# Starting the passage between the first two stages inside the first stage's last group

**Profiler page.** One profiled execution on the slowest core, in us unless ns is written; L12 is line 12 of the kernel. 1 busy time (PEld: TensorE's weight loads), 2 busy tenths in 40 slices (PEclk: granted clock), 3 DMA queues, 4 the chain that ended last, 5 costly groups with the idle time before them and its releaser, 6 DMA issues.

```text
span 2182.3 us, 42616 instructions
## 1 busy us (share of the span) xinstructions
PE 2067.8 (95%) x9416; PEld 1622.4 (74%) x9417; DVE 1326.3 (61%) x3179; ACT 791.8 (36%) x1493; POOL 799.3 (37%) x622
## 2 busy tenths in 40 slices
PE   7999999999979999975999999999999999999997
PEld 4888878888846666653888888887778778888885
DVE  7655555555368888873656565656555455565654
ACT  3444434444345666651222222222222222222222
POOL 5676646676415666651111111111111111111111
PEclk9999999999989999997999999999999999999998
DMA  8766555656535776777855568558765965865544
GB/s 275 260 194 207 179 196 169 208 169 206 191 118 200 257 259 243 254 274 232 207 124 132 123 166 204 130 127 242 199 151 127 289 168 128 236 135 125 130 109 79
DMA packets 293833, 404.89 MB, mean 186 GB/s; under 512 B 50648, under 2 KB 188888, under 8 KB 285920
## 3 DMA queue, kind: packets, MB, share of 16 engines
q1 hardware_dynamic: 166016, 258.78, 37.4%
q0 software_dynamic: 30096, 72.12, 16.1%
q10 hardware_dynamic: 97488, 71.77, 10.4%
HBM read 210.57 MB, written 191.98 MB: 184 GB/s over the span
## 4 chain that ended last, share of the span: by engine, by line
PE 49%; DMA 3%; issue 1%; SPq 1%; DVE 1%; ACTq 0%; ACT 0%; POOL 0%; DVEq 0%; POOLq 0%
PE bank L1805 49%; DMA act_rows<-hact 1%; DMA arow<-act_rows 0%; DMA wbuf<-expert_split 0%; DMA out_rows<-orow,cur_tok 0%; ACTq L1067 0%; SPq L567 0%; DMA expert_rows<-rows,dest 0%; DVE x_t_lo L1651 0%; ACT x_t_hi L1049 0%; DVE orow L1710 0%; DVE gbr L1707 0%; DMA meta<-expert_rows 0%; POOL out_rows L792 0%; ACT gb L1089 0%
## 5 line engine op out<-in xcount | busy, mean ns | idle before, releaser
L1805 PE MATMUL bank<-wbuf,x_t_hi 128*128 x2168 | 685.4, 397 | 30.7 <-DVE x_t_lo L1651 27.6
L792 POOL DMA_INDIRECT out_rows<-orow,cur_tok x135 | 209.0, 1548 | 974.3 <-DVE orow L1710 784.7
L1805 PEld LDWEIGHTS bank<-wbuf,x_t_hi 128*128 128x128 f32 x2168 | 412.0, 190 | 129.0 <-issue 32.5
L1805 PE MATMUL bank<-wbuf,x_t_lo 128*128 x1084 | 430.1, 397 | 0.0
L1805 PE MATMUL bank<-wbuf,act_t_hi 128*128 x1072 | 341.3, 400 | 13.1 <-DVE act_t_lo L1668 8.9
L1657 DVE TENSOR_TENSOR hact<-bank,gact 128x512 f32<-128x512 f32 x135 | 93.3, 691 | 375.4 <-PE bank L1805 358.1
L1805 PEld LDWEIGHTS bank<-wbuf,act_t_hi 128*128 128x128 f32 x1072 | 204.1, 191 | 63.5 <-issue 16.0
L1805 PEld LDWEIGHTS bank<-wbuf,x_t_lo 128*128 128x128 f32 x1084 | 205.8, 190 | 48.2
L1805 PE MATMUL bank<-wbuf,act_t_lo 128*128 x536 | 214.0, 399 | 0.0
L1049 ACT ACTIVATE x_t_hi<-bank 128x512 fp32r<-128x512 f32 x135 | 80.8, 599 | 292.3 <-PE bank L1805 280.2
L1073 ACT ACTIVATE act_t_hi<-bank 128x512 fp32r<-128x512 f32 x132 | 79.0, 598 | 289.3 <-DMA arow<-act_rows 219.5
(11 more groups left out here) (230 smaller groups left out, 3842.5 us busy)
## 6 DMA issues: line engine op xcount, KB each, us to landing
wbuf<-expert_split SPq DMA_DIRECT2D x24, 1536.0 KB
act_rows<-hact ACTq DMA_DIRECT2D x135, 256.0 KB
xrow<-expert_rows SPq DMA_DIRECT2D x538, 64.0 KB
arow<-act_rows ACTq DMA_DIRECT2D x536, 64.0 KB
expert_split<-split_hi SPq DMA_DIRECT2D x32, 768.0 KB, 3.4
expert_split<-split_lo SPq DMA_DIRECT2D x32, 768.0 KB, 5.9
q_rows<-qf SPq DMA_DIRECT2D x16, 1024.0 KB, 6.7
qb<-q_rows SPq DMA_DIRECT2D x16, 1024.0 KB
```

The costliest lines, as they stand in the source:

```text
L792: pool.indirect_dma_start(out=out, out_offset=bass.IndirectOffsetOnAxis(cur_tok[at][:, 0:1], 0), in_=orow[at % 2][:, :], in_offset=None, c ...
L1805: last = mm(dst, stationary(a, f), moving(b, f), start=(first and k == 0), stop=(k == parts * n - 1))
```

**Starting point.**

- time, median of 3 runs: 2166.83 us (2162.35 to 2172.56)
- profiled execution: its time, its span: 2184.38 us, 2182.3 us
- busy over the span: TensorE, VectorE, ScalarE, GpSimd: 95%, 61%, 36%, 37%
- last zk product of stage one ends: about 597.6 us from the span's start
- first projection of stage two starts: 619.54 us

**Task.**

```python
mod = (_silu(L0_c) @ L0_wmod).reshape(L0_c.shape[0], 6, 1, -1)
sa, ca, ga, sb, cb, gb = (mod[:, 0], ..., mod[:, 5])
h = _layernorm(x, axis=-1) * (1 + ca) + sa
# attention: 16 heads of 32
qkv = (h @ w_qkv.T).reshape(B, N, 3, C)
q, k = relu(q), relu(k)
vk = jnp.einsum('bhen,bhdn->bhed', v_pad, k)      # v_pad: v with a row of ones
out = jnp.einsum('bhed,bhdn->bhen', vk, q)
out = out[:, :, :-1] / (out[:, :, -1:] + EPS)
x = x + ga * (out @ w_proj.T + b_proj)
h = _layernorm(x, axis=-1) * (1 + cb) + sb
x = x + gb * ffn(h)                               # router, top 2 of 8 experts
```

**Modification.** In the last group of stage one TensorE now runs, between its last two zk products, `first_values`: the four `project_sums` of entry 0 and the denominators of group 0. The loads of q and x for group 0 are issued inside that group, ahead of its last expert store and of its q store, and those of group 1 right behind it, ahead of `phase1_over`. The other engines' shares of that work wait for single events in place of `phase1_over`, which moves behind the divides of group 0. The addition of the last zk (`add_zk`) moves behind them too. The denominators of group 0 go to bank 0, and its four spreads to banks 1, 2, 3 and 0, so that no spread waits for a divide; the denominators of group 1 are made after the first projection. The diff, without its context and its smaller moves:

```diff
+    def den_bank(g):
+        return D_B if g else Y_B[0]
+    def spread_bank(g, j):
+        return RB_B[j % 2] if g else bank[(j + 1) % HG]
...
 # SyncE, group1 (load_q and load_x are now defined ahead of it)
             if last:
+                sp.wait_ge(s_k, TPG * NG)
+                load_q(0, 0)
                 store_expert(g, 1)
+                load_x(0, 0)
...
+        load_q(1, 1)
+        sp.wait_ge(s_zlo, TPG * NG)
+        sp.wait_ge(s_T, TPG * NG)
+        load_x(1, 1)
         phase1_over(sp)
-        load_q(0, 0)
-        load_x(0, 0)
-        load_q(1, 1)
-        load_x(1, 1)
...
 # GpSimd: den_eps, ln_eps and less_sel ahead of phase1_over
-        phase1_over(pool)
+        pool.wait_ge(s_hlo, TPG * NG)
+        pool.wait_ge(s_q, FC * (NG - 1))
...
 # ScalarE
-        phase1_over(act)
...
+                if b == 0:
+                    act.wait_ge(s_zk, TPG * (NG - 1) + a + 1)
                 act.activation(kvp[0][:, b, a, :], kvp_f[b][a], ACT.Copy).then_inc(s_mhi, 1)
...
-            aden.did(act.activation(rec0[:, :], D_B[:, :], ACT.Ln, bias=den_eps[:, 0:1]))
+            aden.did(act.activation(rec0[:, :], den_bank(g)[:, :], ACT.Ln, bias=den_eps[:, 0:1]))
...
+        act.wait_ge(s_hlo, TPG * NG)
+        act.wait_ge(s_q, FC * NG)
+        act.wait_ge(s_gab, B)
...
-        kvp_hi(0, range(HG))
+        kvp_hi(0, range(HG - 1))
         den_out(0)
-        on_hi(0, 0, 0)
-        on_hi(0, 0, 1)
+        kvp_hi(0, (HG - 1,))
+        for j in range(HG):
+            on_hi(0, 0, j)
+        phase1_over(act)
+        sa_sums(1, H2_B[0], h2t)
         den_out(1)
-        on_hi(0, 0, 2)
-        on_hi(0, 0, 3)
-        sa_sums(1, H2_B[0], h2t)
...
 # VectorE
-                if t == TPG - 1:
+                if t == TPG - 1 and more:
                     add_zk(g)
...
-        phase1_over(dve)
...
+            if b == 0:
+                dve.wait_ge(s_klo, TPG * NG)
+                dve.wait_ge(s_ksum1, TPG * NG)
             tt(kvp_f[b][a], M_B[b][a][:, :], modbc[:, b, 0, :], ALU.mult).then_inc(s_mf, 1)
...
         for a in range(HG):
             kvp_of(0, a)
-        kvp_lo(0)
+        kvp_lo(0, range(HG - 1))
         recip(0)
...
         divide(0, 0, 3)
+        kvp_lo(0, (HG - 1,))
         low_on(2)
         low_on(3)
+        phase1_over(dve)
+        dve.wait_ge(s_free, 2)
+        add_zk(NG - 1)
         keep_ksums(1, H2_B[1])
         hk_of(1, h2t)
...
 # TensorE
+        def first_values(g):
+            pe.wait_ge(s_vp, 32)
+            pe.wait_ge(s_qe, FC * (g + 1))
+            pe.wait_ge(s_ke, TPG * (g + 1))
+            for a in range(HG):
+                project_sums(0, a)
+            denominators(0, 0)
...
                 zk_product(g, 2)
+                first_values(g)
                 zk_product(g, 3)
                 return
...
-        phase1_over(pe)
...
+            if g == 0:
+                pe.wait_ge(s_mf, HG)
+            else:
+                at_least(pe, s_on, HG * g + j - 1)
+            if g == 1 and j == 0:
+                pe.wait_ge(s_zka, NG)
...
-        for a in range(HG):
-            project_sums(0, a)
-        pe.wait_ge(s_zka, NG)
-        denominators(0, 0)
-        pe.wait_ge(s_mf, HG)
-        key_sums(1, H2_B[0], H2_B[1])
-        denominators(1, 1)
         for j in range(HG):
             spread(0, j)
+        phase1_over(pe)
+        pe.wait_ge(s_on, HG - 1)
+        key_sums(1, H2_B[0], H2_B[1])
...
             project(g, par, 0)
+            if g == 0:
+                denominators(1, 1)
```

More of the change, by code:

```diff
@@ L473, in _, with load_q, load_x @@
         sp.dma_start(pes_bc[:, :], pes.partition_broadcast(P)).then_inc(s_const, 16)
+        def load_q(g, par):
+            wait_apart(sp, s_q2, 16 * g)
+            wait_apart(sp, s_on, HG * (g - 1))
+            sp.dma_start(qb[par][:, :, :].rearrange("p f t -> p (f t)"), qd[bass.ds(g * P, P), :]).then_inc(s_q2, 16)
+        def load_x(g, par):
+            wait_apart(sp, s_x2, 16 * g)
+            sp.dma_start(xb[par][:, :, :], group_rows(x, g)).then_inc(s_x2, 16)
         def group1(g, par, b):
@@ L731, in _ @@
         run_groups1(pool, group1, between=mod_rows)
+        pool.wait_ge(s_hlo, TPG * NG)
+        pool.wait_ge(s_q, FC * (NG - 1))
+        pool.memset(den_eps[:, :], DEN_EPS).then_inc(s_sel, 1)
+        pool.memset(ln_eps[:, :], LN_EPS).then_inc(s_sel, 1)
+        pool.memset(less_sel[:, :], 0.0).then_inc(s_sel, 1)
+        spread_from = less_sel[:, :].rearrange("p (a n) -> p a n", n=HEAD)
+        for j in range(NBLK):
+            pool.wait_ge(s_sel, 3 + j)
+            pool.affine_select(out=spread_from, in_=spread_from, compare_op=ALU.not_equal, fill=-1.0, base=-j * BLK,
+                               pattern=[[-COPIES, P // HEAD], [0, HEAD]], channel_multiplier=1).then_inc(s_sel, 1)
         phase1_over(pool)
@@ L736, in _ @@
             pool.memset(rows[i][:, :, C:], 0.0).then_inc(s_free, 1)
-        pool.memset(den_eps[:, :], DEN_EPS).then_inc(s_sel, 1)
-        pool.memset(ln_eps[:, :], LN_EPS).then_inc(s_sel, 1)
-        pool.memset(less_sel[:, :], 0.0).then_inc(s_sel, 1)
         pool.memset(padrow[:, :], 0.0).then_inc(s_padi, 1)
@@ L747, in low_on @@
             pool.tensor_tensor(on[par][1][:, j, :], onf[j][:, :], f32(on[par][0][:, j, :]), ALU.subtract).then_inc(s_onlo, 1)
[L750 to L754, removed]
         def number_rows(g, par):
@@ L1283, in _ @@
         run_groups1(dve, group1)
-        phase1_over(dve)
-        dve.wait_ge(s_const, 16 * 5)
         rst = Steps(dve, s_dene, 1)
@@ L1293, in recip @@
             dve.wait_ge(s_rec0, g + 1)
-            rst.did(stt(den[:, :], D_B[:, :], DEN_EPS, rec0[:, :], ALU.add, ALU.mult))
+            rst.did(stt(den[:, :], den_bank(g)[:, :], DEN_EPS, rec0[:, :], ALU.add, ALU.mult))
             rst.settle()
@@ L1303, in divide, with kvp_lo @@
             at_least(dve, s_onlo, HG * (g - 1) + j + 1)
-            tt(onf[j][:, :], RB_B[j % 2][:, :], qb[par][:, j, :], ALU.mult).then_inc(s_on, 1)
+            tt(onf[j][:, :], spread_bank(g, j)[:, :], qb[par][:, j, :], ALU.mult).then_inc(s_on, 1)
         def kvp_of(b, a):
             dve.wait_ge(s_mp, HG * b + a + 1)
+            if b == 0:
+                dve.wait_ge(s_klo, TPG * NG)
+                dve.wait_ge(s_ksum1, TPG * NG)
             tt(kvp_f[b][a], M_B[b][a][:, :], modbc[:, b, 0, :], ALU.mult).then_inc(s_mf, 1)
-        def kvp_lo(b):
-            for a in range(HG):
+        def kvp_lo(b, parts=range(HG)):
+            for a in parts:
                 dve.wait_ge(s_mhi, HG * b + a + 1)
@@ L1559, in group2 @@
             turn.end(0 if router else ROUTE_STEPS)
-        dve.wait_ge(s_free, 2)
         dve.wait_ge(s_bias, 2)
         tt(bias_r[P // 2:, :, :], gab[P // 2:, :, :], f32(bias_r[P // 2:, :, :]), ALU.subtract).then_inc(s_bias, 1)
+        dve.wait_ge(s_const, 16 * 5)
         tt(rw[:, :, :], rw[:, :, :], rscale[:, :].unsqueeze(2).to_broadcast([P, FC, BLK]), ALU.mult).then_inc(s_prep, 1)
@@ L1861, in values_keys, with denominators, project_sums @@
             last.then_inc(s_kvt, 1)
+        def denominators(g, par):
+            pe.wait_ge(s_q2, 16 * (g + 1))
+            pe.wait_ge(s_prep, 3 if batch_of(g) else 1)
+            if g == 0:
+                pe.wait_ge(s_mf, 1)
+            else:
+                at_least(pe, s_zka, NG if g == 1 else 0)
+                at_least(pe, s_dene, g)
+                at_least(pe, s_lgt, g - 2)
+            for f in range(FC):
+                last = mm(den_bank(g)[f * BLK:(f + 1) * BLK, :], ksums[:, batch_of(g), f, :], qb[par][:, f, :], start=True, stop=True)
+            last.then_inc(s_den, 1)
+        def project_sums(b, a):
+            pe.wait_ge(s_kvm, b + 1)
+            if b:
+                pe.wait_ge(s_mf, HG * b + a // 3)
+            mm(M_B[b][a][:, :], kv[:, b, a * P:(a + 1) * P], wproj_f[:, a, :], start=True, stop=True).then_inc(s_mp, 1)
+        def first_values(g):
[5 more added lines that the diff above has]
+            denominators(0, 0)
         def group1(g, par, b):
@@ L1923, in spread @@
                 pe.wait_ge(s_sel, 3 + NBLK)
-            at_least(pe, s_on, HG * g + j - 1)
-            heads = slice(j * BLK, (j + 1) * BLK)
[L1926 to L1935, removed]
-            project_sums(0, a)
-        pe.wait_ge(s_zka, NG)
-        denominators(0, 0)
-        pe.wait_ge(s_mf, HG)
-        key_sums(1, H2_B[0], H2_B[1])
-        denominators(1, 1)
+            if g == 0:
+                pe.wait_ge(s_mf, HG)
+            else:
+                at_least(pe, s_on, HG * g + j - 1)
+            if g == 1 and j == 0:
+                pe.wait_ge(s_zka, NG)
+            heads = slice(j * BLK, (j + 1) * BLK)
+            mm(spread_bank(g, j)[:, :], less_sel[heads, :], rec[heads, :], start=True, stop=True).then_inc(s_rb, 1)
         for j in range(HG):
             spread(0, j)
+        phase1_over(pe)
+        pe.wait_ge(s_on, HG - 1)
+        key_sums(1, H2_B[0], H2_B[1])
         def rank(g):
```

(1 more changed line is left out.)

**Forecast.** The prediction took a chain of latencies to bound the kernel where the change acts. An earlier first projection (9.5 us), 1.1 given back and perhaps 2.2 from the clock summed to 8.4 to 10.6 saved of 2166.8: 2157.5 us, range 2150 to 2164.

**Effect.** Run time stayed within half a per cent, down by 0.42%.

The kernel takes 2159.89 us after the change (median of 10 runs, 2153.29 to 2166.56) against 2168.89 us before (median of 10 runs, 2161.23 to 2174.22). The ratio is 0.9958, with a 95% interval of 0.9945 to 0.9972: 9.0 us less, and between 6 and 12 by the interval.

What follows compares the result with a forecast made beforehand.

Steps and rivals of the forecast that it cites:

- A chain of latencies, with little work and much waiting: Between stage one's last product (597.6 us) and the first projection (619.54): 22 us with little TensorE work and much waiting.
- 3.3 us stall for group 1's q: Before the first projection: group 1's denominators waited 3.29 us for q's load, group 0's spreads behind them; called the longest stall.
- The first projection 9.5 us earlier: Start of stage two: with the last zk product covering most of the latency chain, the projection starts near 610, not 619.54.
- The denominators of group 1 give 1.1 back: Behind the first projection: group 1's denominators, moved there, give back about 1.1 us of the gain.
- The clock stays up: First projection: at full clock 3.0 us instead of 5.2, saving 2.2 more if TensorE's shorter gaps allow; two chances in three.
- Little comes back: After the divides: zk's addition and scaling occupy VectorE for 6 us, but TensorE has two projections and the values to run.
- The other side: Last group: crowded loads and stores delay the q store, TensorE stalls, clock stays down, residuals slip; 2170 us. Slower by over 0.5%: 0.05.

**Why the prediction was right, and which of its steps were not.**

**The time.** The forecast was 2157.5 us with a range of 2150 to 2164, and "within 0.5%" as the likeliest outcome; the kernel took 2159.89 us, 9.0 less than before (ratio 0.9958, interval 0.9945 to 0.9972). The forecast gain of 8.4 to 10.6 us holds the measured one. Of the 2.4 us between forecast and measured time, 2.1 lie in the kernel before, which took 2168.89 us where 2166.83 had been the starting point.

**The main cause, in pieces.** The gain comes from the passage between stage one and stage two, where a chain of short steps on several engines had TensorE waiting; the change does part of that chain under the last zk product and takes out of it what nothing there needs. The passage is read from the start of the last group's third zk product to the second projection of stage two. It took 32.76 us before and 23.54 after, 9.2 less, which accounts for the whole gain of 9.0. Variants of the kernel split the 9.2 us, each read in one trace:

| step, each added to the one above | stretch, us | saved, us |
|---|---|---|
| kernel before | 32.76 | |
| group 1's denominators behind the first projection | 30.47 | 2.3 |
| early loads of q and x, other banks, no spread waiting for a divide, new order of the splits | 30.38 | 0.1 |
| last zk addition behind the divides, the bias and router scalings with it out of the way | 27.52 | 2.9 |
| weight products and group 0's denominators ahead of the last zk product (the kernel after) | 23.54 | 4.0 |

The largest piece in this order is the interleaving: with the weight products and group 0's denominators put behind the last zk product, TensorE stood idle for 2.92 us waiting for the reciprocal, and the passage took 4.0 us more. The pieces depend on the order in which they are taken: as long as the spreads stood behind denominators that waited for a load until 609.32, an earlier reciprocal would have brought nothing. They also hold what the clock did: it was at half in part of the passage in every row, from about 15.6 us after the third zk product in the first two and the last, and from about 12 us in the other two.

**"A chain of latencies, with little work and much waiting."** The prediction said so of the passage before the change. This was right for TensorE and missed VectorE. In the kernel before, VectorE worked without a gap from 597.61, the end of the last zk product, until the reciprocal began at 606.38; a variant with the zk addition and the scalings put back into that place lost 2.9 us. Part of that ran through ScalarE: its splits of the folded weights waited for VectorE until 602.30, and the logarithm of the denominators stood behind them until 604.63. The prediction named a 3.3 us stall for group 1's q as the longest one and gave VectorE's queue no price of its own, though its sum, reckoned in the new order with the addition behind the divides, contains it. With group 1's denominators alone moved behind the first projection, the spreads came 3.3 us earlier, as that stall said, and the passage fell by 2.3 us, 1.0 being given back, against 9.2 for the whole change. The Trainium skill says in "DVE: scalar operands, raw-bit mode, write accounting and state across instructions", section "Flops that outlive an instruction", that VectorE's queue is one in-order queue. The trace agrees: the reciprocal, behind the low parts of the weights in the queue, started at 606.38, as these ended (603.98 and 2.49 us of work).

**The first projection 9.5 us earlier.** The first projection was to start 9.5 us earlier. It started at 608.92 in place of 619.54, 10.6 earlier, or 10.4 when counted from the third zk product. The moved products delayed the last zk product by 4.5 us, where 4.8 were reckoned, and the first spread followed it at once, at 602.02, where 1 us of idle was reckoned. The divides began 1.2 us behind the spreads in place of 0.7, and the projection 5.7 us behind the divides in place of 5.9.

**The denominators of group 1 give 1.1 back**, as they now stand behind the first projection. They took 1.0 (614.31 to 615.31).

**The clock stays up, two chances in three, worth 2.2 us.** This step, on the clock during the first projection, failed. The granted clock fell from 1.00 to 0.50 (2.4 to 1.2 GHz) at about 607.4, after TensorE had stood idle from 603.47 to 606.11, and the first projection took 5.39 us. The price was nearly right: with two unused products in that gap the clock stayed at 1.00 in the one trace taken, and the passage was 2.46 us shorter. The Trainium skill says in "TensorE: Matmul & The Clock Gate", section "What's actually happening", that the throttled clock is the default state and activity releases it. The trace agrees: the same instructions ran at either clock depending on what stood in the gap. With the clock down the forecast gain was 8.4 us; the passage gained 9.2, as the first projection came 0.9 us earlier than reckoned. That this error and the fallen clock go against each other, and bring the time near the middle of the forecast, is luck.

**Little comes back** of the gain when VectorE does the moved zk addition later. Right. At the ranking of group 1's tokens in the router the lead was 10.8 us (674.00 - 591.97 = 82.03 us from the third zk product before, 662.97 - 591.77 = 71.20 after). About 1.6 us more than in the passage comes from a second fall of the clock in the profiled execution of before (0.78 between 636 and 640, 0.79 between 640 and 644), which none of the six other traces has there; whether every execution of the kernel before has it is open.

**The other side: the q store lands late and TensorE stalls at the moved wait, with the clock down as before.** The late store and the low clock happened, the stall did not. The q store, issued at 592.60, let GpSimd go on only at 605.49, 12.9 us later, with the loads of q and x in front of it. TensorE's next need of it was the key sums, which waited for a divide until 606.11. So the late store cost TensorE nothing, by a margin of about 0.6 us.

**What to carry to other kernels.**

Between two stages, list for each engine what its queue holds from the last product of one to the first of the other; what nothing on the path needs (here a 2.5 us addition, with 1.5 us of scalings) belongs off it, even when another engine shows the longer stall. A product of the old stage can be kept back to cover the first latency chain of the new one, if that chain's inputs are loaded early. Once the passage is short, look at the granted clock: the fall behind a gap of 2.6 us cost as much as one of the pieces above, and unused products in the gap won that back in one trace, though not visibly in the whole time. And read a variant beyond the passage too: most of the 2.4 us that one of them lost in it was back 46 us later, in a trace where the clock did not fall again.

**What the runs showed of the hardware that was not expected.**

- A TensorE gap of 2.64 us, between plain fp32 products on both sides, was followed by the fall of the clock to half, 1.3 us after work had begun again; with the gap cut into pieces of 0.46 and 0.20 us it stayed up. With the zk addition put back ahead of the divides the gap was 1.3 us longer (3.93 us), the fall came ahead of the key sums and made them 1.25 us slower, so that this move cost 2.4 us in the passage, where VectorE's own delay was 1.3. In three other traces the clock fell inside a gap, 0.6, 1.5 and 1.9 us into gaps of 3.76, 3.29 and 2.92 us, so the length of the last gap alone does not tell when it falls.
- At half clock the matmuls of the first projection started 0.43 us apart (ten steps from 609.51 to 613.77), at full clock those of the second 0.23 (615.65, 615.88). The Trainium skill gives 426.7 and 215.7 ns for back-to-back matmuls of this width in "TensorE: Matmul & The Clock Gate", section "Wait — 56ns, not 53.3ns?". The trace agrees on the first and is a little slower on the second.
- Four spreads with 32 rows each, issued in a row into four banks, took 1.45 us; two, into two banks, take 1.13 us at the same clock (622.04 in the kernel after). At half clock four took 2.40 and 2.55 in two traces, and two took 2.08 and 2.15. Four cost little more than two; why wasn't isolated.
